# Three streams of expert blocks instead of four in a two-layer SSM and mixture-of-experts kernel

## The diff under test

There are three streams of 27 blocks. Since 79 blocks don't fill 3 * 27 places, the order is made as a list, and the position at which a stream's buffer is used next is looked up in it: it is three positions later, and two positions later for the last round, which the third stream lacks. The fourth buffer's room (72 to 96 KB from O_WD) holds CW and CB for good; both are loaded after position 8, once the scans of the states, whose inputs lay there, are done. WS2 goes to the third stream's buffer and is loaded after that stream's last block, position 74, instead of position 76. The gathered rows YG take the room of the first two buffers. At the start of the stage the load for position 3 falls away. The flags for "same expert as before" are made for all blocks at once, and those of the three streams' first blocks are then cleared.

```diff
@@ -21,9 +21,14 @@
 NFC = 32
 E0, E1, R = 8, 16, 16
 KB = 1024
-NS, SL = 4, 20
-NB = NS * SL
+NB = 80
 NP = NB - 1
+
+NS, SL = 3, 27
+ORDER = [(j, s) for j in range(SL) for s in range(NS) if s * SL + j < NP]
+STREAM = [s for j, s in ORDER]
+BLOCK = [s * SL + j for j, s in ORDER]
+FOLLOWER = {p: ORDER.index((j + 1, s)) for p, (j, s) in enumerate(ORDER) if (j + 1, s) in ORDER}
 NOT_IN = 8192
 DT_TOP = float(np.log(np.expm1(10.0)))
 
@@ -259,8 +264,8 @@
         QQ = at("QQ1", OG2 + 1856, [128, 4, NT], F32)
         RR = at("RR1", OG2 + 2112, [128, 4, NT], F16)
         BL = at("BL1", OG2 + 2368, [128, 4, NT], F16)
-        EB = at("EB1", OG2, [128, NS, SL], F32)
-        NEQ = at("NEQ1", OG2 + 320, [128, NS, SL], F32)
+        EB = at("EB1", OG2, [128, NB], F32)
+        NEQ = at("NEQ1", OG2 + 320, [128, NB], F32)
         OC = O_WD + 41 * KB
         GC = at("GC", OC, [128, 192], F32)
         TRI = at("TRI", OC + KB, [128, 128])
@@ -283,12 +288,12 @@
         EAT = [at(f"EAT{i}", OB + (30 + i) * KB, [128, 4, 128]) for i in range(2)]
 
         CW = at("CW", O_WD + 72 * KB, [128, 8, 1024])
-        WS2 = at("WS2", O_WD, [128, 8, 1024])
+        WS2 = at("WS2", O_WD + 48 * KB, [128, 8, 1024])
         NYG = 12
-        YG = [at(f"YG{i}", O_WD + (24 + 4 * i) * KB, [128, D], F32) for i in range(NYG)]
+        YG = [at(f"YG{i}", O_WD + 4 * i * KB, [128, D], F32) for i in range(NYG)]
         NXT = 4
         XT = [at(f"XT{i}", OB + 4 * KB * i, [128, D], F32) for i in range(NXT)]
-        CB = at("CB", OB + 26 * KB, [128, D], F32)
+        CB = at("CB", O_WD + 88 * KB, [128, D], F32)
 
         PS = [ctx.enter_context(nc.psum_tensor(f"PS{i}", [128, 512], F32)) for i in range(8)]
 
@@ -476,19 +481,21 @@
                 sync.wait_ge(*x1_out[i].val(14 + i))
                 sync.wait_ge(*xn_out[i].val(14 + i))
             for p in range(NP):
-                b = (p % NS) * SL + p // NS
+                b = BLOCK[p]
                 for dh in range(2):
                     n = 2 * p + dh
                     sync.wait_ge(*ey_ready.val(n))
                     sync.dma_start(out=ysd[b * 128:(b + 1) * 128, dh * 512:(dh + 1) * 512], in_=YB[n % 4][:, :]
                                    ).then_inc(*y_out[n % 4].inc(n, 16))
 
-                if p == NP - 4:
+                if p == 8:
                     sync.wait_ge(*outw_cast.val(0))
-                    sync.wait_ge(*ey_full.val(2 * p + 1))
+                    sync.wait_ge(*h_ready.val(7))
+                    sync.dma_start(out=CB[:, :], in_=W["cb"].broadcast_to([128, D])).then_inc(*cb_in.inc(0, 16))
                     sync.dma_start(out=CW[:, :, :].rearrange("p a b -> p (a b)"), in_=cwb
                                    ).then_inc(*w_in["outw"].inc(0, 16))
-                if p == NP - 3:
+
+                if p == BLOCK.index(NP - 1):
                     sync.wait_ge(*ey_full.val(2 * p + 1))
                     sync.dma_start(out=WS2[:, :, :].rearrange("p a b -> p (a b)"), in_=ws2b
                                    ).then_inc(*w_in["outw"].inc(0, 16))
@@ -497,9 +504,6 @@
             for i in range(NXT):
                 sync.dma_start(out=XT[i][:, :], in_=x1d[i * 128:(i + 1) * 128, :]
                                ).then_inc(*xt_in[i].inc(i, 16))
-            sync.wait_ge(*ea_ready.val(NP - 1))
-            sync.wait_ge(*at_full.val(NP - 1))
-            sync.dma_start(out=CB[:, :], in_=W["cb"].broadcast_to([128, D])).then_inc(*cb_in.inc(0, 16))
             for i in range(NT):
                 sync.wait_ge(*p_v.val((i, "y3")))
                 sync.dma_start(out=out[i * 128:(i + 1) * 128, :], in_=XT[i % NXT][:, :]
@@ -531,14 +535,14 @@
                            ).then_inc(*wcat_out.inc(0, 16))
 
         def load_w13(pool, p):
-            s, b = p % NS, (p % NS) * SL + p // NS
+            s, b = STREAM[p], BLOCK[p]
             pool.indirect_dma_start(out=EW[s][:, 0:8192], out_offset=None, in_=w13c,
                                     in_offset=bass.IndirectOffsetOnAxis(ap=WIX[:, b:b + 1], axis=0),
                                     bounds_check=last_row[0], oob_is_err=False
                                     ).then_inc(*ew13_in[s].inc(p, 16))
 
         def load_w2(pool, p):
-            s, b = p % NS, (p % NS) * SL + p // NS
+            s, b = STREAM[p], BLOCK[p]
             pool.indirect_dma_start(out=EW[s][:, 8192:12288], out_offset=None, in_=w2c,
                                     in_offset=bass.IndirectOffsetOnAxis(ap=WIX[:, b:b + 1], axis=0),
                                     bounds_check=last_row[0], oob_is_err=False
@@ -657,9 +661,6 @@
             load_w2(pool, 0)
             load_w13(pool, 1)
             load_w2(pool, 1)
-            pool.wait_ge(*h_ready.val(7))
-            load_w13(pool, 3)
-            load_w2(pool, 3)
             pool.wait_ge(*s3_full.val((3, 7)))
             load_w13(pool, 2)
             load_w2(pool, 2)
@@ -668,12 +669,12 @@
                     pool.wait_ge(*rt_full.val(p))
                     load_rows(p + NXR)
 
-                if p + NS < NP:
+                if p in FOLLOWER:
                     pool.wait_ge(*e3_full.val(p))
-                    load_w13(pool, p + NS)
-                if p >= 1 and p - 1 + NS < NP:
+                    load_w13(pool, FOLLOWER[p])
+                if p - 1 in FOLLOWER:
                     pool.wait_ge(*ey_full.val(2 * (p - 1) + 1))
-                    load_w2(pool, p - 1 + NS)
+                    load_w2(pool, FOLLOWER[p - 1])
 
             for n in range(2 * NP - 4, 2 * NP):
                 pool.wait_ge(*y_out[n % 4].val(n))
@@ -1212,7 +1213,7 @@
                 m.then_inc(*rt_full.inc(p))
 
             def first(p, lo, bank, full):
-                w = EW[p % NS]
+                w = EW[STREAM[p]]
                 for dc in range(8):
                     m = pe.matmul(PS[bank][:, :], lhsT=XRT[p % 2][:, dc, :],
                                   rhs=w[:, lo + dc * 512:lo + (dc + 1) * 512], start=dc == 0, stop=dc == 7)
@@ -1222,7 +1223,7 @@
             pe.wait_ge(*sa_ready.val(31))
             for p in range(NP + 1):
                 if p < NP:
-                    pe.wait_ge(*ew13_in[p % NS].val(p))
+                    pe.wait_ge(*ew13_in[STREAM[p]].val(p))
                     pe.wait_ge(*rt_ready.val(p))
                     if p >= 2:
                         pe.wait_ge(*es_ready.val(p - 2))
@@ -1243,7 +1244,7 @@
                     first(p, 4096, 3 + p % 2, e3_full)
                 if p > 0:
                     pe.wait_ge(*at_ready.val(p - 1))
-                    pe.wait_ge(*ew2_in[(p - 1) % NS].val(p - 1))
+                    pe.wait_ge(*ew2_in[STREAM[p - 1]].val(p - 1))
                     for dh in range(2):
                         n = 2 * (p - 1) + dh
                         if p >= 2:
@@ -1251,7 +1252,7 @@
                         for ic in range(4):
                             lo = 8192 + ic * 1024 + dh * 512
                             m = pe.matmul(PS[6 + dh][:, :], lhsT=EAT[(p - 1) % 2][:, ic, :],
-                                          rhs=EW[(p - 1) % NS][:, lo:lo + 512], start=ic == 0, stop=ic == 3)
+                                          rhs=EW[STREAM[p - 1]][:, lo:lo + 512], start=ic == 0, stop=ic == 3)
                         m.then_inc(*ey_full.inc(n))
 
         def out1(pe, n):
@@ -1691,13 +1692,12 @@
             step("c0", vec.tensor_tensor(PROD[:, :, :, :], PR[:, :, :, :],
                                          SC[:, :, :].unsqueeze(1).broadcast_to([128, 4, NT, 16]), OP.mult))
             step("c", vec.tensor_reduce(CK[:, :, :], PROD[:, :, :, :], AX.X, OP.add))
-            flat = EB[:, :, :].rearrange("p s j -> p (s j)")
-            same = NEQ[:, :, :].rearrange("p s j -> p (s j)")
+            flat, same = EB[:, :], NEQ[:, :]
             step("eb0", vec.tensor_tensor(EBT[:, :, :], END[:, :].unsqueeze(1).broadcast_to([128, NB, 16]),
                                           block.unsqueeze(2).broadcast_to([128, NB, 16]), OP.is_le))
             step("eb", vec.tensor_reduce(flat, EBT[:, :, :], AX.X, OP.add))
-            step("first", vec.memset(NEQ[:, :, 0:1], 0.0))
-            step("same", vec.tensor_tensor(NEQ[:, :, 1:SL], EB[:, :, 1:SL], EB[:, :, 0:SL - 1], OP.is_equal))
+            step("same", vec.tensor_tensor(NEQ[:, 1:NB], EB[:, 1:NB], EB[:, 0:NB - 1], OP.is_equal))
+            step("first", vec.memset(NEQ[:, 0:(NS - 1) * SL + 1:SL], 0.0))
             step("row", vec.tensor_scalar(flat, flat, 128.0, part, OP.mult, OP.add))
             step("wix", vec.scalar_tensor_tensor(WIX[:, :], same, float(NOT_IN), flat, OP.mult, OP.add))
 
```

## What the kernel has to compute

```python
xn = _layernorm(x)                                    # x: [8, 2048, 1024]
# recurrence
x_b = einsum('btd,ed->bte', xn, b_w) + b_b
h_t = lam * h_{t-1} + (1 - lam) * x_b[t]
attn = einsum('btd,ed->bte', h_all, c_w) + c_b        # c_w = "C", c_b = the constants
# experts: 16, inner size 512, four per token (c is 0 for the others)
h1 = einsum('td,edi->tei', xt, w1); h3 = einsum('td,edi->tei', xt, w3)
y  = einsum('tei,eid,te->td', silu(h1) * h3, w2, c)
z  = silu(xt @ ws1) * (xt @ ws3) @ ws2                # shared expert, inner size 1024
x  = x + attn + y + z
```

## Baseline

| | before |
|---|---|
| time, median of 3 runs | 1986.74 us |
| the profiled execution: its time, its span | 1991.62 us, 1990.0 us |
| TensorE busy (matmuls) | 1804.2 us, 91% |
| VectorE, ScalarE, GpSimd busy | 47%, 23%, 21% |
| DMA moved | 346.48 MB, mean 174 GB/s |
| chain that ended last, by engine | PE 69%, DMA 18%, DVE 7%, issue 3% |
| expert matmuls with w1 and w3 (L1217) | 300.6 us in 1264 |
| expert matmuls with w2 (L1253) | 151.5 us in 632 |
| C's matmuls (L1266) | 66.7 us in 256, idle before them 33.3 us |

### Its profile

How to read it: one execution, slowest core, us unless ns; L and a number is a source line. 1 busy time by engine, 2 the same in 40 slices (tenths; PEclk the granted TensorE clock), 3 DMA queues, 4 the chain that set the end, 5 groups by cost and what they waited for, 6 DMA issues and landing times.

```text
span 1990.0 us, 28654 instructions; the slowest of 8 cores (1950.4 to 1990.0 us)
## 1 busy us (share of the span) xinstructions
PE 1804.2 (91%) x9404; PEld 848.6 (43%) x9404; DVE 940.8 (47%) x1446; ACT 452.5 (23%) x721; POOL 412.2 (21%) x474
## 2 busy tenths in 40 slices
PE   3596999999999989999999997999899999998874
PEld 2342444444434434444434443445455455553331
DVE  3663555555552135555552178513233333332877
ACT  1521112222212122222212142123233233331000
POOL 0100001100000000000000011314454445442542
PEclk9798999999999999999999998999999999999997
DMA  7979566699966558999946599427877869577997
GB/s 182 202 126 156 178 147 124 106 130 129 130 128 132 135 120 128 131 131 130 129 88 146 132 143 110 164 103 226 290 213 240 263 199 253 181 275 235 330 324 278
DMA packets 103566, 346.48 MB, mean 174 GB/s; under 512 B 28352, under 2 KB 28608, under 8 KB 92928
## 3 DMA queue, kind: packets, MB, share of 16 engines
q0 software_dynamic: 60944, 233.28, 61.1%
q1 hardware_dynamic: 42480, 111.37, 16.2%
HBM read 577.48 MB, written 127.40 MB: 354 GB/s over the span
## 4 chain that ended last, share of the span: by engine, by line
PE 69%; DMA 18%; DVE 7%; issue 3%; ACT 2%; DVEq 0%; SPq 0%; ACTq 0%; POOLq 0%
PE PS L1020 18%; PE PS L1217 12%; PE PS L1096 10%; PE PS L1253 6%; DMA STR<-st 4%; DMA YG<-ysd,POS 4%; DMA XS<-x 3%; DMA ysd<-YB 3%; PE PS L1198 3%; PE PS L1192 3%; PE PS L1036 2%; PE PS L1022 2%; PE PS L1029 2%; DVE XT L1738 2%; PE PS L912 2%
## 5 line engine op out<-in xcount | busy, mean ns | idle before, releaser
L1020 PE MATMUL PS<-XNT,STR 128*128 128x512 bf16 x2048 | 485.7, 380 | 8.8 <-DMA STR<-st 5.5
L1217 PE MATMUL PS<-EW,XRT 128*128 128x512 bf16 x1264 | 300.6, 381 | 1.7 <-ACT XRT L813 1.3
L1020 PEld LDWEIGHTS PS<-XNT,STR 128*128 128x128 bf16 x2048 | 197.3, 98 | 240.4 <-issue 18.0
L1474 DVE TENSOR_TENSOR AR<-PS,SR 128x512 bf16<-128x512 f32 x256 | 176.2, 688 | 250.7 <-ACT SR L840 239.6
L840 ACT ACTIVATE SR<-PS 128x512 bf16<-128x512 f32 x256 | 139.5, 594 | 503.3 <-PE PS L1022 495.4
L1096 PE MATMUL PS<-WD,ACTT 128*128 128x512 bf16 x1024 | 229.0, 382 | 0.0
L1217 PEld LDWEIGHTS PS<-EW,XRT 128*128 128x128 bf16 x1264 | 120.9, 98 | 134.2 <-issue 5.8
L1578 DVE TENSOR_TENSOR EA<-PS,ES 128x512 bf16<-128x512 f32 x79 | 54.6, 692 | 244.5 <-PE PS L1217 244.5
L1253 PE MATMUL PS<-EW,EAT 128*128 128x512 bf16 x632 | 151.5, 382 | 12.4 <-DVE YB L1586 11.3
L599 POOL DMA_DIRECT2D STR<-st x61 | 32.5, 533 | 573.0 <-PE PS L1036 573.0
L1096 PEld LDWEIGHTS PS<-WD,ACTT 128*128 128x128 bf16 x1024 | 99.9, 98 | 120.2 <-issue 4.6
(11 more groups left out here) (213 smaller groups left out, 1956.7 us busy)
## 6 DMA issues: line engine op xcount, KB each, us to landing
ysd<-YB SPq DMA_DIRECT2D x158, 256.0 KB
STR<-st POOLq DMA_DIRECT2D x64, 608.0 KB, 9.6
w13c<-w POOLq DMA_DIRECT2D x32, 1024.0 KB, 17.8
XS<-x SPq DMA_DIRECT2D x32, 512.0 KB, 10.8
w2c<-w POOLq DMA_DIRECT2D x16, 1024.0 KB, 16.4
WD<-wd POOLq DMA_DIRECT2D x16, 512.0 KB, 10.3
x1p<-XS SPq DMA_DIRECT2D x16, 512.0 KB, 5.2
XST<-x1p SPq DMA_DIRECT2D x16, 512.0 KB, 3.7
```

The lines of the kernel that those rows point to most:

```text
L1020: pe.matmul(bank[:, :], lhsT=w[:, k * 1024 + dc * 128:k * 1024 + (dc + 1) * 128], rhs=XNT[:, dc, tok], start=dc == 0, stop=False)
L1217: m = pe.matmul(PS[bank][:, :], lhsT=XRT[p % 2][:, dc, :], rhs=w[:, lo + dc * 512:lo + (dc + 1) * 512], start=dc == 0, stop=dc == 7)
L1474: vec.tensor_tensor(AR[n % 4][:, :], PS[2 + i % 2][:, :], SR[n % 3][:, :], OP.mult).then_inc(*a_ready.inc(n))
```

## Forecast, written ahead of the run

TensorE was taken to bound the expert stage; in the output stage the DMA engines were 0.99 busy and VectorE 42.75 us of 50. Sum: 1986.7 - 12 (output stage) + 4 (expert stage) = 1979 us, between 1965 and 1995 us.

## On the chip

The kernel now needs 1.4% more time.

The changed kernel took 2016.47 us in the median (3 runs, 2008.9 to 2023.94 us), the kernel before 1986.74 us (3 runs, 1985.58 to 1992.04 us). The ratio is 1.0136, with an interval of 1.0096 to 1.0175, so the change costs some 1.4%. The profiled execution took 2016.47 us against 1991.62 us.

A forecast was written before the change was run, and what follows sets the result against it.

The forecast's parts named there:

- the output stage: Stage behind the expert stage: 4.7 MB less traffic, VectorE and gathers start earlier, 9 to 13 us gained, 12 in the sum.
- the missing fourth buffer: Expert stage: w1 and w3 get about 13.5 us to land instead of 19.3 us; put at 3 to 8 us lost.
- a load that falls away: Expert weights: one stream's load is no longer needed with three streams, saving about 2 us.
- loading C's weights (CW) and the constants (CB) early: Expert stage: moved to where the DMA engines are 0.45 busy, which should be free.
- the cost of two neighbouring changes: Expert stage: two expert changes in neighbouring streams should now cost some 5 us, where they cost nothing before.
- The rival named in the prediction: Expert stage: changes coincide in all three streams, 8 us or more each, three or four times, near 1998 us; no separate chance.

## Afterwards

### Why the prediction was wrong

The forecast was 1979 us, 8 us faster than 1986.7 us, within 1965 to 1995 us: 12 us less in the output stage, 4 us more for the missing fourth buffer (3 to 8 us, less 2 us for a load that falls away), nothing for loading C's weights (CW) and the constants (CB) early. The kernel became 1.4% slower, 2016.47 us.

**Main cause: the fourth buffer was what hid the loads at changes of expert, and going to three streams without it was priced at 3 to 8 us where it costs 18 us on the mean core and more on the slowest.** With three buffers w1 and w3 of a new expert have some 13.5 us to land instead of 19.3 us (three blocks of 5.85 us, not four, less the 4 us or so before the buffer is free and the load issued). TensorE's waits for weights in the expert stage grew from 0.2 us to 17.6 us on the mean of the cores, and to 41.6 us on the slowest. Call a stop the time that a block takes beyond 5.85 us. With CW and CB loaded late as before, and nothing changed but the streams, the stops are 22.7 us on the mean against 4.7 us, and 17.0 us of weights are waited for. With the weight loads at changes left out the stops are 1.2 us, the expert stage takes 463.9 us instead of 493.6 us, and the kernel 1965.44 us (before: 1981 us on that chip). Four streams with four buffers, turned so that three of them change in the same round, wait 0.6 us for weights, have 6.7 us of stops and take 1.0028 times the time of before. There loads came in close threes six times against ten with three streams, so part of that low sum is that fewer loads coincided; but six close threes with four buffers brought almost no wait for weights.

The step that failed is the sizing of this term. The forecast took the cost of two neighbouring changes (some 5 us) about once and didn't count how often three come together; its rows were of one core, core 5, whose 11.3 us of waits before were spread over three stops. In the changed kernel core 1 loads w1 and w3 three times within 23 us, from 1382, from 1482 and again from 1563 us, 3 MB with w2 each, and the DMA engines are full for 30 us or so each time. These three cost some 18, 10 and 14 us of core 1's 56 us of stops, the first with CW and CB among them. Between 1490 and 1520 us it reads (TensorE's busy time first; last its granted clock, the DMA share, GB/s):

```profile
1490.00:1500.00 10.00, 8.20 (x47) 3.90 (x45) 2.76 (x4) 2.36 (x4) 4.76 (x5) 1.00 1.02 310
1500.00:1510.00 10.00, 7.27 (x30) 3.54 (x31) 1.38 (x2) 2.09 (x3) 1.12 (x2) 0.66 1.03 362
1510.00:1520.00 10.00, 8.07 (x46) 3.62 (x45) 3.89 (x6) 1.99 (x3) 3.93 (x4) 1.00 0.97 332
```

Core 5 of the kernel before had such a trio too, from 1402, 1411 and 1424 us, and lost 8.5 us by it, but waiting for YB buffers and not for weights. The rival named in the prediction, changes that coincide in all three streams at 8 us or more each with an end near 1998 us, was the right mechanism, still too small.

**The two-position lead of the last rounds was overlooked.** The change itself says that the third stream lacks the last rounds. With streams of 27, 26 and 26 blocks, where the lead is three positions throughout, the stops of the last three positions went from 5.5 us on the mean (10.0 us on the slowest core) to zero. This is part of the 18 us. The total gained little by it: core 1 then waited 8.4 us for ws2 in the output stage, and this stage grew by 5.0 us on the mean.

**Loading C's weights and the constants early was called free, since the DMA engines were 0.45 busy; it cost 7.6 us of stops on the mean core (30.3 us against 22.7 us with both late).** That share was read from core 5 at 1380 to 1390 us, before the first changes. The two loads (2.6 MB) stand in the queue of the stores to ysd, and they arrive together with the first changes of expert. On core 3, CW was issued at 1390.2 us and took this long:

```profile
L495 SPq DMA_DIRECT2D CW<-cwb x1: 577/577/577, 1390.2 to 1390.2; - x1
...
DMA to landing us min/median/max: 21.3/21.3/21.3
```

Stores issued behind it wait, the four YB buffers (two blocks, 11.7 us) fill, and TensorE stands, 6.3 us here. The stop at positions 11 to 16 is 9.3 to 18.7 us, on every core; with both loads late it is 4.9 us on the mean instead of 13.9 us, with CW in eight pieces between the stores 6.7 us. But such waits for YB lie there on cores 2 to 5 and 7 alone (5.4 to 12.3 us); on cores 0, 1 and 6 TensorE waited nearly only for weights (7.6 to 15.7 us), whose loads shared the engines with CW. On the mean the waits for YB, 4.7 us, are gone both with CW late and with the pieces. So at least this much is the place in the stores' queue; how the rest divides between the order and the added traffic wasn't separated, since the pieces also spread the load over 41 us. The Trainium skill, "DMA: Bandwidth & Descriptors", section "Queues, rings and completion order", says that descriptors of one queue are consumed in ring order on each DMA engine; the trace agrees: on core 3 not one packet of a store begins between 1397.4 and 1409.2 us, while those of the constants and of CW begin from 1396.5 to 1410.0 us. Without changes of expert the same loads at the same place cost nothing (0.0 us at positions 11 to 16).

**The output stage was forecast rightly, at the low end.** 9 to 13 us were expected. The waits of 21.1 us for CB and 7.6 us for ws2 are gone, the wait for the last stores fell from 29.1 to 24.1 us on the slowest cores, and the stage went from 175.0 to 166.3 us on the mean, 8.7 us (9.5 us between the slowest cores). On these VectorE began 8.0 us behind the last expert matmul instead of 23.1 us (about 10 us was forecast), the gathers 7.4 us instead of 10.9 us (about 4 us was forecast). It was worth a third of what was lost: the slowest core was 1336.3 + 478.9 + 174.9 = 1990 us before and 1330.0 + 519.5 + 165.4 = 2015 us after.

**The slowest core was not thought of.** The mean core got 10.5 us slower, the slowest 24.9 us. The cores differ by their routing, which sets how many changes come together; the expert stage was 462.9 to 478.9 us long over the cores before and 478.0 to 519.5 us after. A loss that differs from core to core is paid at its maximum.

What stays open: why core 0, whose streams change nearly together as well, lost only 6.0 us at positions 17 to 75 where core 1 lost 28.3 us. Its loads come less close: its two threes begin within 30 and 26 us, those of core 1 within 21 and 20 us. But the data alone don't fix it. In the three runs of the changed kernel core 0 spans 1977.3, 2007.4 and 1975.9 us and core 6 1977.3, 1992.4 and 2020.7 us, on the same data. So the loss of one core in one profiled execution isn't to be taken as its constant; the means over eight cores are firmer. Whether traffic of neighbouring cores is part of it wasn't tried. Nor is the 6.9 us by which the expert stage began earlier explained; it began 4.5 us earlier in the kernel with four turned streams too, where nothing ahead of it had changed, so much of it may be the scatter between runs.

### What to carry to other kernels

A buffer of prefetch is worth what its lead hides in the worst cluster of loads, not on the average: take the time that the engines need for all transfers that can fall together (here three times 3 MB at about 330 GB/s, an estimate of 28 us, beside the stores) and hold it against the lead (13.5 us), on the core whose data are the worst. A big load into a quiet stretch is free only if nothing urgent stands behind it in its queue and the stretch is quiet on every core; cut it into pieces between the stores. Judge a time by the step from block to block on every core: TensorE's busy time hardly moved here (1804.2 to 1809.9 us) while the kernel got 1.4% slower. When a stream runs out and the others go on, the lead of their buffers shrinks.

### What the hardware showed that was not expected

A stop costs more than its own length, since TensorE comes back at the lower of its two clock levels. On core 1 it stood idle for 4.53 us up to 1502.73 us; the eight matmuls after it, and eight of the same kind once the clock was back:

```profile
1502.73 3.57 PE L1218 MATMUL PS<-EW,XRT 128*128 128x512 bf16 x8 [4.53 <-DMA EW<-w13c,WIX]
...
1513.31 1.89 PE L1218 MATMUL PS<-EW,XRT 128*128 128x512 bf16 x8 [1.70 <-DMA EW<-w13c,WIX]
```

3.57 us against 1.89 us, with a granted clock of 0.66 over 1500 to 1510 us and 0.50 (the 1.2 GHz level) in the idle stretch from 1410 to 1420 us. After the shorter stop of 1.70 us the clock had not fallen (1.00 over 1510 to 1520 us).

The 2 MB of CW, for which 6.4 us is the estimate at 330 GB/s, took 21.3 us to land on core 3 with stores and an expert's load beside it, and 11.8 us there when no expert changed.
